# Group norm, projections and position bias in one stage per layer, second layer's values by way of memory, attentions written out without a loop

**Trace summary.** The page is one execution under the profiler, slowest core; times in us unless marked ns, Lnnn a source line. Parts: engine busy times, 40 slices in busy tenths (PEclk is TensorE's granted clock), DMA queues, the critical chain, the costliest instruction groups (busy, mean ns, idle before and its releaser), DMA issues. The chain is left out here.

```text
span 3279.3 us, 94851 instructions
## 1 busy us (share of the span) xinstructions
PE 2889.2 (88%) x34200; PEld 1920.0 (59%) x34200; DVE 2484.8 (76%) x5171; ACT 1864.8 (57%) x3434; POOL 1903.4 (58%) x1561
## 2 busy tenths in 40 slices
PE   1996999997379766999999999999999999999977
PEld 1553677774245543666666666666666666666654
DVE  6744788885765545888888888888888888888854
ACT  3333667674333433666666666666666666666655
POOL 3452555551212103777777777777777777777762
PEclk9996999998689657999999999999999999999989
DMA  2426555656222697222222222222222222223114
GB/s 118 174 88 145 132 134 141 143 134 208 104 90 87 171 210 205 51 51 51 52 51 52 51 51 51 51 51 51 51 51 51 51 51 51 54 62 63 29 41 145
DMA packets 162461, 294.95 MB, mean 90 GB/s; under 512 B 78522, under 2 KB 112404, under 8 KB 156564
## 3 DMA queue, kind: packets, MB, share of 16 engines
q1 hardware_dynamic: 162052, 289.43, 34.7%
HBM read 189.37 MB, written 85.45 MB: 84 GB/s over the span
## 5 line engine op out<-in xcount | busy, mean ns | idle before, releaser
L1704 POOL TENSOR_TENSOR fprob_low<-fprob 128x768 f16<-128x768 f32 x1008 | 1449.8, 1467 | 487.1 <-ACT fprob L1672 487.0
L1715 DVE TENSOR_REDUCE fpart_max<-fmax_acc 128x1 f32<-128x384 f32 x2592 | 1354.6, 556 | 301.5 <-PE fmax_acc L1543 285.6
L1672 ACT ACTIVATE fprob<-fscores 128x768 f32<-128x768 f32 x1296 | 1049.1, 810 | 640.7 <-PE fscores L1572 640.6
L1543 PE MATMUL fmax_acc<-fk_m,fq_m 128*128 128x384 f16 x2592 | 850.8, 329 | 39.5 <-DMA fident<-in_ident 34.7
L1570 PE MATMUL fscores<-fq_a,fk_a 128*128 128x384 f16 x2592 | 847.6, 327 | 40.0 <-issue 30.8
L1572 PE MATMUL fscores<-fq_b,fk_b 97*128 97x384 f16 x2592 | 850.9, 328 | 8.8 <-issue 8.8
L1596 PE MATMUL fout_acc<-fv,fprob 128*128 128x65 f16 x7776 | 611.7, 191 | 2.5 <-POOL fprob_low L1704 2.1
L1597 PE MATMUL fout_acc<-fv,fprob_low 128*128 128x33 f16 x7776 | 595.8, 179 | 2.5 <-issue 2.5
L1596 PEld LDWEIGHTS fout_acc<-fv,fprob 128*128 128x128 bf16 x7776 | 542.7, 97 | 78.8 <-POOL fprob_low L1704 5.2
L1597 PEld LDWEIGHTS fout_acc<-fv,fprob_low 128*128 128x128 f16 x7776 | 487.1, 96 | 61.7 <-issue 4.1
L1089 POOL TENSOR_TENSOR prob_low<-prob 128x242 f16<-128x242 f32 (+2 forms) x360 | 250.0, 716 | 256.4 <-ACT prob L1047 255.6
(11 more groups left out here) (128 smaller groups left out, 3822.5 us busy)
## 6 DMA issues: line engine op xcount, KB each, us to landing
q_a<-q_hi SPq DMA_DIRECT2D x48, 432.0 KB, 5.7
fq_a<-q_hi SPq DMA_DIRECT2D x48, 432.0 KB, 7.7
q_a<-q_lo SPq DMA_DIRECT2D x24, 432.0 KB, 7.4
row_bias<-x SPq DMA_DIRECT2D x24, 432.0 KB, 7.8
col_bias<-x SPq DMA_DIRECT2D x72, 144.0 KB, 3.9
fq_a<-q_lo SPq DMA_DIRECT2D x24, 432.0 KB, 8.5
fq_a<-col_bias SPq DMA_DIRECT2D x24, 432.0 KB, 12.0
fq_b<-row_bias SPq DMA_DIRECT2D x24, 432.0 KB, 14.9
```

Of the source, the lines that this page charges most:

```text
L1543: nc.tensor.matmul(max_acc[:, piece_bank(g, u, j), 0:PIECE], q_m[:, b, tile * 128:(tile + 1) * 128], k_m[:, b, piece * PIECE:(piece + 1) * ...
L1672: nc.scalar.activation(prob[:, k % RING, :].rearrange("p (j n) -> p j n", j=2), scores[:, 2 * (k % 2):2 * (k % 2) + 2, 0:UNIT], ACT.Exp).t ...
L1704: engine.tensor_tensor(prob_low[:, k % RING, :], prob[:, k % RING, :], prob[:, k % RING, :].bitcast(BF16)[:, 1::2], ALU.subtract).then_inc ...
L1715: nc.vector.reduce_max(part_max[:, u % 2, j // PIECES, j % PIECES:j % PIECES + 1], max_acc[:, piece_bank(g, u, j), 0:PIECE], axis=AX.X).th ...
```

**Old kernel.**

| | us |
|---|---|
| time before, median of 3 runs | 3285.41 (3283.49 to 3287.42) |
| profiled execution, its own time | 3281.58 |
| profiled execution, span | 3279.3 |
| TensorE matmul busy | 2889.2 (88%) |
| VectorE busy | 2484.8 (76%) |
| GpSimd busy | 1903.4 (58%) |
| ScalarE busy | 1864.8 (57%) |

**Computes.**

```python
def layer0(x):                     # neighbourhood attention
    q, k, v = split(x @ qkv_w.T + qkv_b)
    k, v = concat(k, reg_k), concat(v, reg_v)
    attn = softmax(where(mask, q @ k.T / sqrt(32), -1e30))
    return (attn @ v) @ out_w.T + out_b
def layer1(x):                     # full attention with position bias
    q, k, v = split(x @ qkv_w.T + qkv_b); q = q * 32 ** -0.5
    rel_h = einsum('bhwc,hkc->bhwk', q, Rh)
    rel_w = einsum('bhwc,wkc->bhwk', q, Rw)
    attn = softmax(q @ k.T + rel_h[..., :, None] + rel_w[..., None, :])
    return (attn @ v) @ proj_w.T + proj_b
x = x + layer0(group_norm(x))
x = x + layer1(group_norm(x))
```

**Patch.**

`group_norm`, `project` and `position_bias` become one function, `front`, one block of engine programs per layer. TensorE starts the first chunk when the first pieces of the norm are done: six pieces come ahead of chunk 0, three ahead of chunk 2, and the nine of the second image ahead of chunks 6 to 11. The blocks are put in another order, so that the first two blocks of rows of q come out first for both images. In the second layer the 144 groups of the position bias are dealt out from the fifth block on, one or two behind each chunk and each v tile; they use four PSUM banks (eight before), two q buffers and two store slots (three before), and the chunks and v tiles share the other four banks. The v tiles of the second layer are stored to memory as they come, and the attention loads each head's share from there in runs of 130 bytes (from SBUF before). `each_stage` is a plain loop at build time, so that all 24 stages of both attentions are written out.

```diff
 def each_stage(engine, stage):
-    for b in range(B):
-        stage(0, b)
-    with engine.Fori(1, HEADS - 1) as h:
+    for h in range(HEADS):
         for b in range(B):
             stage(h, b)
-    for b in range(B):
-        stage(HEADS - 1, b)
...
+def front(nc, ctx, x, values, layer, dram, sem):
...
+    blocks = [(0, 0), (1, 0), (0, 1), (1, 1)] + [(m, b) for m in range(2, 2 * CT) for b in range(B)]
...
+    def pieces_before(n):
+        if n == 0:
+            return range(0, 2 * CT)
+        if n == 2:
+            return range(2 * CT, PER_B)
+        if NA <= n < 2 * NA:
+            return range(PER_B + (n - NA) * 3 // 2 + (n - NA) % 2, PER_B + (n - NA + 1) * 3 // 2 + (n - NA + 1) % 2)
+        return range(0)
...
+    TURN_FROM = first_chunk[4]
+    TURN_OVER = CHUNKS - TURN_FROM + len(v_tiles) - 4
+    def groups_after(s):
+        if s < 0:
+            return range(0)
+        return range(min(ITEMS * NG, ITEMS * NG * s // TURN_OVER), min(ITEMS * NG, ITEMS * NG * (s + 1) // TURN_OVER))
...
+        @block.tensor
...
+            def turn(g):
+                pair, axis, at0 = g // NG // 2, g // NG % 2, g % NG * GQ
+                if g == 0:
+                    pe.wait_ge(table_ready, 2)
+                if g % NG == 0 and axis == 0:
+                    pe.wait_ge(q_in[pair % 2], 96 * (pair // 2 + 1))
+                if g >= 4:
+                    pe.wait_ge(turn_lo_ready, g - 3)
+                for at in range(at0, at0 + GQ):
+                    for half in range(2):
...
+                        last = nc.tensor.matmul(dst, table[0:3 * D, axis, SIDE - 1 - at:SIDE + 63 - at], src,
+                                                start=True, stop=True)
+                last.then_inc(turn_ready, 1)
+            pe.wait_ge(w_lo_ready, 1)
+            n = 0
+            for m, b in blocks:
+                cols = slice(m * 128, (m + 1) * 128)
+                for a in range(chunks(m, b)):
+                    if m == 0:
+                        last_piece = b * PER_B + a // 2 * CT + CT - 1
+                        pe.wait_ge(x_lo_ready[0], last_piece // 2 + 1)
+                        pe.wait_ge(x_lo_ready[1], (last_piece + 1) // 2)
...
+                    last.then_inc(acc_ready, 1)
+                    for g in groups_after(slot_of(n)):
+                        turn(g)
+                    n += 1
...
+            for j, (b, tile) in enumerate(v_tiles):
...
+                for g in groups_after(slot_of_v(j)):
+                    turn(g)
...
+                    for p in todo:
+                        normalise(p)
+                        if p % 2 == 0 and p > todo[0]:
+                            x_low(dve, nc.vector, p - 1)
...
-                own = values[:, bass.ds(h, 1), b * TILES:(b + 1) * TILES].rearrange("p o t n -> p (o t) n")
+                own = dram["values1"][b * TILES:(b + 1) * TILES, :, bass.ds(h, 1)].rearrange("t p o n -> p t (o n)")
                 sp.dma_start(v[:, b], own).then_inc(main_in[b], 16)
...
+            phase(front, x, values, 0)
+            phase(attention, x, values, 0)
+            phase(mix, x, 0)
+        phase(front, x, None, 1)
+        phase(attention_full, x)
+        phase(mix_tokens, x)
```

More of the change, by code:

```diff
@@ L137, in split_halves @@
     return halves[:, 0::2], halves[:, 1::2]
-def norm_and_project(nc, ctx, x, values, layer, dram, sem):
+def front(nc, ctx, x, values, layer, dram, sem):
+    regs = REGS if layer == 0 else 0
+    PARTS = 3 if layer == 0 else 2
+    THIRD = TOK // 3
     w_hi = ctx.enter_context(nc.sbuf_tensor(f"w_hi{layer}", [128, CT, 3 * C], F16))
     w_lo = ctx.enter_context(nc.sbuf_tensor(f"w_lo{layer}", [128, CT, 3 * C], F16))
-    with ExitStack() as own:
-        group_norm(nc, own, x, w_hi, w_lo, layer, dram, sem)
-    project(nc, ctx, x, w_hi, w_lo, values, layer, dram, sem)
@@ L148, in group_norm @@
[L148 to L155, removed]
-    if layer == 0:
[L157 to L163, removed]
+    if layer == 0:
+        w = ctx.enter_context(nc.sbuf_tensor("w0", [128, CT, 3 * C], F32))
+        reg_rows = ctx.enter_context(nc.sbuf_tensor("reg_rows", [128, CT * REGS], F32))
+        other = ctx.enter_context(nc.sbuf_tensor("other0", [128, 2, TOK + REGS], F16))
+    else:
+        q = ctx.enter_context(nc.sbuf_tensor("bias_q", [128, 2, 2, B, TOK], F16))
+        w = q[:, 0].rearrange("p s b n -> p (s b n)").bitcast(F32)[:, 0:CT * 3 * C].rearrange("p (t n) -> p t n", t=CT)
+        slot = ctx.enter_context(nc.sbuf_tensor("bias_slot", [128, 2, 2, ALL], F16))
+        table32 = ctx.enter_context(nc.sbuf_tensor("table32", [128, 2, 2 * SIDE], F32))
+        table_hi = ctx.enter_context(nc.sbuf_tensor("table_hi", [128, 2, 2 * SIDE], F16))
+        table = ctx.enter_context(nc.sbuf_tensor("table", [128, 2, 2 * SIDE + 64], F16))
+        v_out = ctx.enter_context(nc.sbuf_tensor("v_out", [128, 3, HEADS, VW], F16))
+        other = None
@@ L164, in group_norm @@
+    normed = ctx.enter_context(nc.sbuf_tensor(f"gn_out{layer}", [128, 3, THIRD], F32))
     stats = ctx.enter_context(nc.sbuf_tensor(f"stats{layer}", [128, CT * B * NA, 6], F32))
@@ L173, in group_norm @@
     rstd = ctx.enter_context(nc.sbuf_tensor(f"rstd{layer}", [128, CT, B], F32))
-    sums = ctx.enter_context(nc.psum_tensor(f"sums{layer}", [128, 2, 512], F32))
+    bias = ctx.enter_context(nc.sbuf_tensor(f"bias{layer}", [128, 2 * CT], F32))
+    q_bias = ctx.enter_context(nc.sbuf_tensor(f"q_bias{layer}", [128, CT], F32))
+    v_bias = ctx.enter_context(nc.sbuf_tensor(f"v_bias{layer}", [128, C], F32))
+    full = ctx.enter_context(nc.sbuf_tensor(f"full{layer}", [128, 3, UNIT], F32))
+    v_full = ctx.enter_context(nc.sbuf_tensor(f"v_full{layer}", [128, 3, C], F32))
@@ L177, in group_norm @@
+    w_lo_ready = sem(f"w_lo_ready{layer}")
+    regs_in = sem("regs_in") if layer == 0 else None
+    regs_hi_ready = sem("regs_hi_ready") if layer == 0 else None
+    regs_lo_ready = sem("regs_lo_ready") if layer == 0 else None
     chain = sem(f"gn_chain{layer}")
[L178 to L181, removed]
+    moment_ready = sem(f"moment_ready{layer}")
+    moment_sum = sem(f"moment_sum{layer}")
@@ L182, in group_norm @@
     var_ready = sem(f"var_ready{layer}")
     sd_ready = sem(f"sd_ready{layer}")
+    normed_ready = sem(f"gn_out_ready{layer}")
+    x_hi_ready = sem(f"x_hi_ready{layer}")
+    x_lo_ready = [sem(f"x_lo_ready{layer}_{i}") for i in range(2)]
+    bias_in = sem(f"bias_in{layer}")
+    acc_ready = sem(f"acc_ready{layer}")
+    full_ready = sem(f"full_ready{layer}")
+    bias_ready = sem(f"bias_ready{layer}")
+    high_ready = sem(f"high_ready{layer}")
+    low_ready = sem(f"low_ready{layer}")
+    other_ready = sem("other_ready") if layer == 0 else None
@@ new lines, in front @@
+    stored = [sem(f"stored{layer}_{i}") for i in range(2)]
+    v_full_ready = sem(f"v_full_ready{layer}")
+    v_high_ready = sem(f"v_high_ready{layer}")
+    v_low_ready = sem(f"v_low_ready{layer}")
+    v_stored = [sem(f"v_stored{i}") for i in range(3 if layer == 1 else 0)]
+    tables_in = sem("tables_in") if layer == 1 else None
+    table_clear = sem("table_clear") if layer == 1 else None
+    table_hi_ready = sem("table_hi_ready") if layer == 1 else None
+    table_ready = sem("table_ready") if layer == 1 else None
@@ new lines, in front @@
+    q_in = [sem(f"q_in{i}") for i in range(2 if layer == 1 else 0)]
+    turn_ready = sem("turn_ready") if layer == 1 else None
+    turn_hi_ready = sem("turn_hi_ready") if layer == 1 else None
+    turn_lo_ready = sem("turn_lo_ready") if layer == 1 else None
+    slot_stored = [sem(f"slot_stored{i}") for i in range(2 if layer == 1 else 0)]
+    pieces = [(t, b, b * TOK + i * THIRD) for b in range(B) for i in range(3) for t in range(CT)]
+    PER_B = CT * 3
+    blocks = [(0, 0), (1, 0), (0, 1), (1, 1)] + [(m, b) for m in range(2, 2 * CT) for b in range(B)]
@@ new lines, in chunks @@
+    def chunks(m, b):
+        return NA + (1 if regs and m >= CT and b == 0 else 0)
+    first_chunk = [sum(chunks(*blk) for blk in blocks[:i]) for i in range(len(blocks) + 1)]
+    CHUNKS = first_chunk[-1]
+    def pieces_before(n):
[6 more added lines that the diff above has]
+        return range(0)
@@ new lines, in front, with slot_of, slot_of_v @@
+    v_tiles = [(b, j) for b in range(B) for j in range(TILES)] + ([(B, 0)] if regs else [])
+    GQ = 4
+    NG = SIDE // GQ
+    ITEMS = HEADS if layer == 1 else 0
+    TURN_FROM = first_chunk[4]
[4 more added lines that the diff above has]
+        return range(min(ITEMS * NG, ITEMS * NG * s // TURN_OVER), min(ITEMS * NG, ITEMS * NG * (s + 1) // TURN_OVER))
+    def slot_of(n):
+        return n - TURN_FROM
+    def slot_of_v(j):
+        return CHUNKS - TURN_FROM + j
@@ new lines, in width, with source, by_strip, by_row @@
+    def width(a):
+        return UNIT if a < NA else regs
+    def source(b, a):
+        return (b * TOK + a * UNIT) if a < NA else ALL
+    def by_strip(buf, a):
```

(262 more changed lines are left out.)

331 lines of the change are left out of this document (71 added, 260 removed).

**Outcome.** New time over old: 0.9826, so faster.

The changed kernel takes 3227.79 us, median of four runs (3222.15 to 3231.32), against 3284.45 (3281.64 to 3287.42) beside it: a ratio of 0.9826, 95% interval 0.9808 to 0.9844. That is 57 us or 1.7% faster; with 2% as the margin it counts as the same, to which the forecast gave a chance of 0.02. The direction was forecast, the size was not: 125 us were expected, and the time lies above the range that was given. The profiled execution's span is 3220.3 us, against 3279.3.

A forecast was written before the change was run, and what follows sets the result against it. It took VectorE to bound the norm, TensorE the projections, values and second attention, and transfers the bias. Savings of 20 + 67 + 42 less 4, about 125 us, gave 3160 us, between 3095 and 3225.

The forecast's parts named there:

- The forecast of 42 us for this term: Second attention: straight code should have none of TensorE's 39.6 us of pauses for instructions, nor the first attention's 4.6: 42 us.
- the forecast's way to end slower: Written-out attentions: a 3.8 us pause in each of 48 stages, 182 us instead of 44, kernel 3336 us; slower 0.05.
- The weaving of projections, values and bias: Second layer: projections, values and bias, woven together, estimated at 250 us instead of 317, so 67 us saved.
- the forecast had 310: Second layer's woven stage, norm to position bias: forecast length 310 us.
- The first step that failed: Second layer's bias matmuls on TensorE: 96 us at clock 0.51, perhaps 65 at full clock, in a TensorE total of 230.
- The second step that failed: Second layer's stored values: 7.2 MB at the bias stage's rate, counted as another 30 us of DMA share.
- the sum of all shares: Second layer's DMA engines: 135 + 35 + 2 us of share and 30 for stored values, about 200 us.
- The norm: Norm in both layers: starting TensorE after six of 18 pieces saves 10 us a layer, 20 in all.
- The step that failed: Norm: twelve later pieces cost VectorE 25 us beside two blocks where it is busy for 11; some 18 us waiting return.
- The values' short runs: Second attention's value loads: added packets where transfers are not the limit, a few microseconds ahead of the first stage; 4 us.

**Why the prediction was wrong.**

**The main cause of the outcome is the loop that was written out.** Ten of the twelve heads ran in a loop before; written out alone, in the kernel before, the two attentions made it 46 us faster (ratio 0.986); with everything the ratio is 0.9826, so weaving, reordering and the values' way through memory together gave about 11 us (each ratio is known to 0.2%). The forecast of 42 us for this term (pauses of 39.6 us in the second attention and 4.6 in the first) was near, and its mechanism is shown for the second attention. There TensorE stopped once per turn of the loop, with nothing that the profile shows to wait for, nine times by 3.2 to 3.8 us, and eight more times by up to 1.4 us: 39.6 us in all. Straight code has none of it.

That the sum came so near is in part luck. With the loop alone written out, the second attention, from its first matmul to its last, fell from 1926 to 1879 us. Idle time of TensorE fell by 34 us, since waits for VectorE took 8 us of the pauses back (27.3 us before, 35.3 after); its busy time fell by 12 us, which the forecast had not counted. Behind a pause TensorE ran at a lower granted clock for some microseconds, as here behind the one that ended at 1904.2 us in the kernel before (stretch, length, busy time and count per engine, granted clock, DMA share, GB/s):

```profile
1904.20:1914.00 9.80, 9.79 (x111) 6.34 (x112) 6.86 (x15) 5.52 (x10) 5.65 (x4) 0.84 0.43 108
1914.00:1926.00 12.00, 11.24 (x149) 7.53 (x148) 10.57 (x23) 7.63 (x13) 9.24 (x8) 1.00 1.02 203
```

In the first attention the 4.6 us of pauses that the forecast counted brought nothing: 498.9 us from its first matmul to its last before, 500.6 written out, because waits for a DMA grew from 19.5 to 27.8 us.

The long pauses fall together with fetches of code: in each of the nine a 16 KB transfer of the instruction queue starts 0.4 to 0.5 us after TensorE has stopped. In the second attention this queue moved 3.60 MB with the loop and 3.10 MB without, so the loop saved no fetching there. In the first it did, with 0.21 MB against 0.82, and its ten pauses were 0.5 us at most. That straight code would run dry too, with a pause in each of the 48 stages, was the forecast's way to end slower; it did not come true. The Trainium skill, on the page "Runtime: NRT & Kernel Launch", section "Instruction fetch mechanics", says that a taken branch to code outside the current window has to fetch it before going on; the trace agrees, with up to 3.8 us a turn.

**The weaving of projections, values and bias was forecast at 67 us and gave about 3.** With the norm in it, the second layer's stage went from 387 to 376 us, where the forecast had 310; 8 of these 11 us were won by the end of the fourth block, ahead of the first bias group (109.1 us from the stage's start before, 100.8 after), and from there to the stage's end it took 277.7 us before and 275.0 after. The first step that failed took the bias matmuls, 96 us busy at granted clock 0.51, for slow because of the clock, and put them at "perhaps 65 at full clock". In the changed kernel their busy time was 96.9 us, at granted clocks of 0.98 behind the chunks and 0.85 behind the value tiles; with 0.96 in the latter, when ScalarE issued the value stores, it was 96.5. Half of them read q by columns, 48 numbers that lie 96 bytes apart. With the reads turned to rows, count and size unchanged (the column bias then holds other numbers), the busy time fell to 44.9 us and the stage by 24 us. In the kernel before, a group of eight column matmuls passed every 0.96 us at granted clock 0.50, TensorE busy throughout, and in the changed one sixteen take 2.08 us at 1.00: 120 and 130 ns each, no faster at the higher level (1.2 and 2.4 GHz). Only the row half became faster with the clock: within a group its matmuls start about 36 ns apart at 0.50 and 22 ns at 1.00. On the page "SBUF — State Buffer" (section "Door 1: The DMA port swizzle", the note on cachelines) the Trainium skill says that accesses which each cross to a new 16-byte line pay a penalty; these reads do so at every number, and the trace agrees, with 90 ns for each matmul. No run tried a stride between 2 and 96 bytes, so that the line is the reason is not shown.

**The second step that failed counted the value stores as bytes, not as places in a queue.** Their 30 us of share were in the sum, and the sum of all shares, about 200 us, was right. But one queue issued the stores of the bias items and of the values in turn; a value store stood behind twelve issues that took 9.9 us, the ring of three buffers filled, and ScalarE, VectorE and TensorE stopped one after the other (ScalarE 53.9 us in six waits, TensorE idle for 35 of 130 us). With the value stores issued by ScalarE the same bytes moved in 103 us instead of 130, and the kernel was 33 us faster.

The two together account for most of what the forecast missed: with contiguous reads and the stores issued by ScalarE together the stage takes 322 us, against 376 measured and 310 forecast. The transfers are then at shares of 0.92 behind the chunks and 0.79 behind the value tiles; what holds the last 12 us is open.

**The norm was forecast at 20 us and gave about 12.** In the first layer, where nothing else was woven in, the stage went from 246.9 to 243.0 us, and in the second layer the end of the fourth block came 8 us earlier, where the forecast had 10 us each. Most of it came with the one block of programs for norm and projections, not with the order of its work: with all pieces put ahead of the first chunk again, TensorE still started that chunk at 46 us instead of 78, and the kernel's ratio was 0.9834 against 0.9826, so the order of pieces among chunks is worth 3 us or nothing. The step that failed took VectorE, whose busy time was estimated rightly, to be busy without a break. The first layer from the first piece to the end of the second block on VectorE, in the kernel before and in the changed one (columns as above, VectorE is the third busy time):

```profile
34.50:99.80 65.30, 21.76 (x120) 11.97 (x121) 50.62 (x52) 25.11 (x32) 33.73 (x26) 1.00 0.08 30
```

```profile
34.50:98.20 63.70, 35.90 (x142) 16.38 (x143) 47.86 (x52) 24.42 (x33) 35.10 (x28) 0.78 0.07 28
```

TensorE did start 32 us earlier, and then waited: pieces and chunks pass through VectorE, ScalarE and GpSimd in one fixed order, so that each waits for the other's round trip, and VectorE idled for 16 us, as it had for 15 before. Between its waits TensorE also ran at a lower granted clock, 0.78 against 1.00 over the stretch. This account is read from the trace; no experiment separates the two.

**The values' short runs,** forecast at 4 us, cost nothing that can be seen: the load of a stage landed in 15.3 us (median) instead of 11.5, and no wait of TensorE inside the second attention ends on it.

**What to carry to other kernels.**

Before a slow stage is woven into a busy one, ask of each of its operations whether the clock, the access pattern or a neighbour made it slow: a matmul that reads its operand with a wide stride stays slow at full clock. Transfers that feed a short ring should not share an issuing queue with long bursts; sum the queue's issue times in order, not only the bytes. A loop's turn can be priced from the trace, as the engine's waits on nothing but "issue", once per turn. Writing it out returned about that much where the engine was the limit (46 us for 39.6 in the second attention), and nothing where the engine came to wait for a DMA in its place (4.6 us in the first).

**What the runs showed of the hardware that was not expected.**

A matmul of 96 columns whose moving operand of 16-bit numbers is read 96 bytes apart took about 130 ns at granted clock 1.00, and 120 ns at 0.50; read contiguously, 90 ns less. Twelve issues of 144 KB each held the issuing queue for 9.9 us, while the same stores from two queues ran beside each other with a share of 0.74 in place of 0.57. A pause of 3.8 us for code cost more than its length: the granted clock was 0.84 over the 9.8 us behind it.
